# Edge tiles pinned at counted ranks about every 470 edges, chained over runs of blocks

### What is the reference?

```python
def layer(h, src, dst, norm, W, b, g, be):          # twice
    h = h @ W
    h = tanh(segment_sum(h[src] * norm[:, None], dst) + b)
    return layernorm(h) * g + be

x = x + gcn(relu(layernorm(x)))                      # two of layer()
h = relu(layernorm(x))
aggr = segment_sum(relu(h[src] + edge_attr), dst)
x = x + (h + relu(relu((h + aggr) @ W1 + b1) @ W2 + b2))   # the last relu is over the second product
```

### What does the change do?

A run of edges was up to 1,500 edges of neighbouring blocks, with one counted start. Now the first seven blocks are a chain each and the rest form chains of about 24 x 128 edges; inside a chain a *pin* stands at a fixed node about every 470 expected edges (1,400 in the first seven), and each pin begins a piece of four tiles (twelve). The rank of each pin is counted. A piece starts at the least of its own rank and the starts of the pieces before it in the chain plus their tiles' edges, which a scan on VectorE takes as a running minimum, so no edge is left between pieces. The band of a tile follows from all pins behind it. Counting looks only at the part of the edge list where the pin can lie. The source and destination lists are first copied into one DRAM tensor, so that a piece's two lists come by one DMA; the last 2,048 rows of edge attributes are copied into a padded tensor. The flag also takes in that the starts were not clamped and that the destinations are sorted. The aside that takes the rows moves from block 62 to 90, the flag from 72 to 96.

```diff
-        z, spread = 4.5, 1500
+        z, heads, run, per, gap, far = 4.5, 7, 24, 4, 470.0, 1400.0
...
-        supers, b = [], 0
-        while b < blocks:
-            e = b + 1
-            while e < blocks and before((e + 1) * block) - before(b * block) <= spread:
...
+        chains = [(b, b + 1) for b in range(heads)]
+        while chains[-1][1] < blocks:
+            b = e = chains[-1][1]
+            while e < blocks and (e == b or before(e * block) - before(b * block) < run * part):
                 e += 1
+            chains.append((b, blocks if blocks - e < 4 else e))
+        self.pins, self.tiles_of, self.slot_of, self.bands, self.behind, self.chain_of = [], [], [], {}, [], []
+        self.supers_of = []
         slot = 0
+        for c, (b, e) in enumerate(chains):
             first, stop = b * block, min(e * block, n_nodes)
+            r0, count = before(first), before(stop) - before(first)
+            step, tiles = (far, 3 * per) if e == b + 1 else (gap, per)
+            pins = [first]
+            while True:
+                n = round(node_of(r0 + len(pins) * step) / (2 * slabs)) * 2 * slabs
+                if before(n) - r0 > count - 0.55 * step:
+                    break
+                pins.append(n)
+            at = [before(n) - r0 for n in pins]
+            begin = [j * tiles for j in range(len(pins))]
+            end = max(begin[j] + math.ceil((count - at[j] + z * math.sqrt(count - at[j]) + 2) / part)
+                      for j in range(len(pins)))
+            begin.append(max(end, begin[-1] + 1))
+            pins.append(stop)
+            self.supers_of.append(list(range(len(self.pins), len(self.pins) + len(pins) - 1)))
+            for j in range(len(pins) - 1):
+                t_n = begin[j + 1] - begin[j]
+                if slot // part != (slot + t_n - 1) // part:
+                    slot = -(-slot // part) * part
+                self.pins.append(pins[j])
+                self.tiles_of.append(t_n)
+                self.slot_of.append(slot)
+                self.behind.append(begin[j] * part)
+                self.chain_of.append(c)
+                for t in range(begin[j], begin[j + 1]):
+                    lo = min(node_of(r0 + at[k] + least(part * (t - begin[k]))) for k in range(j + 1))
+                    hi = min(node_of(r0 + at[k] + most(part * (t - begin[k]) + part - 1)) + 1 for k in range(j + 1))
+                    hi = min(pins[j + 1], -(-math.ceil(hi) // (2 * slabs)) * 2 * slabs)
+                    lo = min(max(first, int(lo) // (2 * slabs) * 2 * slabs), hi - 2 * slabs)
+                    self.bands[slot + t - begin[j]] = (lo, hi)
+                slot += t_n
...
+        self.near_end = []
+        for n, t_n in zip(self.pins, self.tiles_of):
+            left = n_edges - before(n)
+            self.near_end.append(left - z * math.sqrt(left) - 2 < part * t_n)
+        wide = part * part
+        self.looked, self.below = [], []
+        for n in self.pins:
+            groups = [(min(lo for lo, _ in some) * block, max(hi for _, hi in some) * block)
+                      for some in (self.spans[t:t + part] for t in range(0, len(self.spans), part))]
+            under = [g for g, (_, hi) in enumerate(groups) if hi <= n]
+            open_ = [g for g, (lo, hi) in enumerate(groups) if lo < n < hi]
+            g0, g1 = (min(open_), max(open_) + 1) if open_ else (len(under) - 1 if under else 0, len(under) if under else 1)
+            self.looked.append((g0, g1))
+            pads = len(groups) * wide - n_edges if g1 == len(groups) else 0
+            self.below.append(g0 * wide + (g1 - g0) * wide / 2 - pads)
+        self.order, self.at, left, tiles, done = [], [], list(range(len(chains))), 0, 0
         total = sum(self.tiles_of)
+        chain_tiles = [sum(self.tiles_of[i] for i in some) for some in self.supers_of]
         while left:
-            i = min(left, key=lambda i: (abs(tiles + self.tiles_of[i] - total * (
-                done + supers[i][1] - supers[i][0]) / blocks), i))
-            left.remove(i)
-            self.order.append(i)
-            tiles, done = tiles + self.tiles_of[i], done + supers[i][1] - supers[i][0]
-            self.at += range(*supers[i])
+            c = min(left, key=lambda c: (abs(tiles + chain_tiles[c] - total * (
+                done + chains[c][1] - chains[c][0]) / blocks), c))
+            left.remove(c)
+            self.order += self.supers_of[c]
+            tiles, done = tiles + chain_tiles[c], done + chains[c][1] - chains[c][0]
+            self.at += range(*chains[c])
...
+                if i == 8:
+                    sp.wait_ge(lin_in, 16 * 3)
+                    sp.wait_ge(src_in, 16 * 6)
+                    for k, tile in enumerate((edge_rows, src_edge)):
+                        sp.dma_start(edges[k].rearrange("(g p e) -> p g e", p=P, e=P), tile[:, :, :]
+                                     ).then_inc(edges_kept, 16)
+                    sp.wait_ge(pool_set, SET_ONES)
+                    sp.dma_start(last_attr[LAST_E:LAST_E + 2 * GROUP, :].rearrange("(p u) d -> p (u d)", u=2 * U), no_attr[:, :]
+                                 ).then_inc(attr_kept, 16)
                 if i >= ring0:
                     k = i - ring0
                     if k == 0:
+                        sp.wait_ge(edges_kept, 16 * 2)
                         sp.wait_ge(dve_part, STARTS)
-                    if k < SUPERS:
-                        t_n, slot = plan.tiles_of[k], plan.slot_of[k]
-                        r = sp.value_load(starts[0:1, k:k + 1], min_val=0, max_val=E - P * t_n)
-                        for to, v, landed in ((dst_rows, dst, dst_in), (src_rows, src, src_in)):
-                            sp.dma_start(to[slot % P:slot % P + t_n, slot // P, :],
-                                         v[ds(r, P * t_n)].rearrange("(t e) -> t e", e=P)).then_inc(landed, 16)
+                    for j in range(2 * k, 2 * k + 2) if k < EARLY else range(k + EARLY, min(k + EARLY + 1, SUPERS)):
+                        t_n, slot = plan.tiles_of[j], plan.slot_of[j]
+                        r = sp.value_load(starts[0:1, j:j + 1], min_val=0, max_val=E)
+                        sp.dma_start(edge_got[slot % P:slot % P + t_n, slot // P, :, :],
+                                     edges[:, ds(r, P * t_n)].rearrange("k (t e) -> t k e", e=P)).then_inc(dst_in, 16)
...
-            for i, (t_n, (b, _)) in enumerate(zip(plan.tiles_of, plan.supers)):
-                pool.memset(cuts[:, i:i + 1], 0.5 - b * BLOCK)
-                last = pool.memset(bound[:, i:i + 1], float(E - P * t_n))
+            for i, n in enumerate(plan.pins):
+                last = pool.memset(cuts[:, i:i + 1], 0.5 - n)
+            last.then_inc(pool_set, 1)
+            pool.memset(zero_row[:, :], 0.0)
+            for i, t_n in enumerate(plan.tiles_of):
+                off = plan.behind[i] + plan.chain_of[i] * APART
+                pool.memset(rank_of[:, i:i + 1], plan.below[i] - off)
+                pool.memset(tiles_behind[:, i:i + 1], float(off))
+                pool.memset(start_lo[:, i:i + 1], float(E - LAST_E if plan.near_end[i] else 0))
+                last = pool.memset(start_hi[:, i:i + 1], float(E if plan.near_end[i] else E - P * t_n))
             last.then_inc(pool_set, 1)
...
             def find_starts():
                 dve.wait_ge(pe_part, RANKED)
                 dve.wait_ge(pool_set, SET_RANKS)
-                dve.tensor_scalar(rank_f[:, :], ps[2][0:1, 0, 0:SUPERS], -0.5, float(E - 2 * P * P), ALU.mult, ALU.add
-                                  ).then_inc(v_step, 1)
+                dve.scalar_tensor_tensor(out=rank_f[:, :], in0=ps[2][0:1, 0, 0:SUPERS], scalar=-0.5, in1=rank_of[:, :],
+                                         op0=ALU.mult, op1=ALU.add).then_inc(v_step, 1)
                 dve.wait_ge(v_step, step.up())
-                dve.tensor_tensor(starts[:, :], rank_f[:, :], bound[:, :], ALU.min).then_inc(dve_part, 1)
+                dve.tensor_tensor_scan(least_f[:, :], zero_row[:, :], rank_f[:, :], float(1 << 23), ALU.add, ALU.min
+                                       ).then_inc(v_step, 1)
+                dve.wait_ge(v_step, step.up())
+                dve.tensor_tensor(start_f[:, :], least_f[:, :], tiles_behind[:, :], ALU.add).then_inc(v_step, 1)
+                dve.wait_ge(v_step, step.up())
+                dve.tensor_tensor(held_f[:, :], start_f[:, :], start_lo[:, :], ALU.max).then_inc(v_step, 1)
+                dve.wait_ge(v_step, step.up())
+                dve.tensor_tensor(held_f[:, :], held_f[:, :], start_hi[:, :], ALU.min).then_inc(v_step, 1)
+                dve.wait_ge(v_step, step.up())
+                dve.tensor_copy(starts[:, :], held_f[:, :]).then_inc(dve_part, 1)
+                dve.scalar_tensor_tensor(out=same_f[:, :], in0=held_f[:, :], scalar=0.0, in1=start_f[:, :], op0=ALU.add,
+                                         op1=ALU.is_equal, accum_out=same_n[:, :])
...
```

(91 more changed lines are left out.)

30 lines of the change are left out of this document (16 added, 14 removed).

### What did one profiled run look like?

The page is one execution under the profiler, slowest core; times in us unless marked ns, Lnnn a source line. Parts: engine busy times, 40 slices in busy tenths (PEclk is TensorE's granted clock), DMA queues, the critical chain, the costliest instruction groups (busy, mean ns, idle before and its releaser), DMA issues.

```text
span 2562.9 us, 51515 instructions
## 1 busy us (share of the span) xinstructions
PE 2065.7 (81%) x15372; PEld 1856.3 (72%) x15372; DVE 2046.5 (80%) x5738; ACT 2023.6 (79%) x5688; POOL 1652.5 (64%) x2852
## 2 busy tenths in 40 slices
PE   5000399999999868888888899962999999999988
PEld 4000399888899867877788788951888888888776
DVE  8858488878788665999999999896778778776665
ACT  4869578888798594888887878584999999987855
POOL 4968777777777717777767566403777767755430
PEclk9999999999999788999999989785999999998969
DMA  3789778888898565466665656443566556554433
GB/s 132 256 300 403 254 242 300 292 267 291 268 303 298 189 225 182 151 195 208 188 200 186 191 181 189 134 142 129 162 181 179 173 177 177 168 163 142 141 104 104
DMA packets 262429, 523.35 MB, mean 204 GB/s; under 512 B 101244, under 2 KB 102544, under 8 KB 262148
## 3 DMA queue, kind: packets, MB, share of 16 engines
q1 hardware_dynamic: 218468, 451.39, 51.6%
q0 software_dynamic: 43680, 68.58, 11.4%
HBM read 324.98 MB, written 194.81 MB: 203 GB/s over the span
## 4 chain that ended last, share of the span: by engine, by line
PE 45%; DVE 27%; POOL 9%; ACT 6%; DMA 5%; issue 5%; SPq 2%; DVEq 0%; ACTq 0%
PE ps L1342 21%; POOL got_f_ L758 8%; DVE hot_ L996 7%; PE ps L1377 7%; PE ps L1387 6%; PE ps L1326 6%; PE ps L1358 5%; DVE stat_a_ L828 4%; DVE stat_b_ L828 4%; DMA got_f_<-table,src_of 3%; DVE rows_f_ L1072 3%; DVE y_f_ L1063 2%; DMA table<-rows_f_ 2%; DVE low_f_ L968 2%; ACT rows_f_ L1149 1%
## 5 line engine op out<-in xcount | busy, mean ns | idle before, releaser
L758 POOL DMA_INDIRECT got_f_<-table,src_of x1365 | 1443.1, 1057 | 749.7 <-issue 369.7
L1342 PE MATMUL ps<-hot_,high_f_ 128*96 128x304 f32 (+46 forms) x3750 | 1002.7, 303 | 151.8 <-DVE hot_ L996 148.8
L1342 PE MATMUL ps<-hot_,low_f_ 128*96 128x304 f32 (+46 forms) x3750 | 973.6, 298 | 0.0
L1342 PEld LDWEIGHTS ps<-hot_,high_f_ 128*96 128x96 f32 (+1 forms) x3750 | 672.7, 179 | 224.0 <-DVE low_f_ L968 111.5
L996 DVE TENSOR_SCALAR hot_<-node_at,dst_of 128x240 fp32r<-128x240 f32 (+36 forms) x1644 | 754.4, 496 | 75.3 <-PE ps L1342 69.8
L1342 PEld LDWEIGHTS ps<-hot_,low_f_ 128*96 128x96 f32 (+1 forms) x3750 | 674.5, 180 | 28.5
L1179 ACT ACTIVATE y_f_<-ps,ds 128x96 f32<-128x96 f32 x1568 | 386.8, 374 | 81.2 <-PE ps L1358 80.1
L1167 ACT COPY z_f_<-ps 97x1024 f32<-97x1024 f32 (+2 forms) x294 | 300.8, 1023 | 168.6 <-PE ps L1342 168.0
L828 DVE BATCH_NORM_STATS2 stat_a_<-y_f_ 128x6 f32<-128x192 f32 x976 | 304.5, 350 | 5.4 <-ACT y_f_ L1179 4.2
L1326 PE MATMUL ps<-ident_f,in_f_ 128*97 128x128 f32 (+1 forms) x1568 | 220.1, 287 | 99.8 <-DMA in_f_<-table 99.8
L1200 ACT ACTIVATE y_f_<-y_f_,shift_a_,rstd_a_ 128x96 f32<-128x96 f32 x784 | 293.3, 506 | 0.0
(11 more groups left out here) (120 smaller groups left out, 2459.0 us busy)
## 6 DMA issues: line engine op xcount, KB each, us to landing
x_f_<-in_x SPq DMA_DIRECT2D x146, 384.0 KB, 5.9
table<-rows_f_ SPq DMA_DIRECT2D x98, 396.0 KB
in_f_<-table SPq DMA_DIRECT2D x98, 396.0 KB
table<-rows_f_ SPq DMA_DIRECT2D x98, 392.0 KB
in_f_<-table SPq DMA_DIRECT2D x98, 392.0 KB
table<-rows_f_ SPq DMA_DIRECT2D x98, 388.0 KB
in_f_<-table SPq DMA_DIRECT2D x98, 388.0 KB
skip<-x_f_ SPq DMA_DIRECT2D x97, 384.0 KB, 4.1
```

The lines of the kernel that those rows point to most:

```text
L758: pool.indirect_dma_start(out=got_f[g][:, u * w:(u + 1) * w], out_offset=None, in_=table[:, :], in_offset=bass.IndirectOffsetOnAxis(ap=src ...
L1342: last = pe.matmul(acc[0:w, h, :].rearrange("m (s p) -> m s p", p=P)[:, :, p0:p0 + pw], part[:, u * wide_w:u * wide_w + w], hot_view(slot, ...
```

### How fast was the old version?

| | |
|---|---|
| time, median of 3 | 2566.18 us |
| profiled execution | 2564.72 us, span 2562.9 us |
| PE / PEld busy | 2065.7 / 1856.3 us |
| VectorE / ScalarE / GpSimd busy | 2046.5 / 2023.6 / 1652.5 us |
| gathers (line 758) | 1365, three passes of 455 tiles |
| edge matmuls (line 1342) | 2 x 3750, four for each pair |
| one-hots (line 996) | 1644 |

### What did the forecast say?

The prediction took TensorE (45%) and VectorE (27%) to lead the chain that ended last; 105 us less in the passes and 20 us more in the first stage net about 85 us, giving 2480 us, range 2415 to 2550 us.

### Faster or slower?

New time over old: 0.9739, so faster.

The kernel after takes 2500.31 us, the median of 4 runs (2496.29 to 2502.15), against 2566.35 us for the kernel before (4 runs): a ratio of 0.9739, 95% interval 0.9722 to 0.9756. It is 66 us faster.

What follows compares the result with a forecast made beforehand.

Steps and rivals of the forecast that it cites:

- a sum of 140 us: All three passes: at most 140 us saved, about 90 us from edge matmuls and some 50 us from one-hots.
- The passes together gain 105 us: All three passes: 105 us counted on out of 140 us at most, as other engines stand close behind.
- the 90 us forecast: Edge matmuls, 21% of the chain (538 us): 17% less, about 90 us.
- a count that the prediction called nearly the same: Tiles, 455: their number was to stay nearly the same, and gathers, one per tile, hardly to fall.
- A wide matmul takes 166 ns and a narrower one 106, so today's mix takes 135 ns and the new one 112: TensorE's edge matmuls: prices from 28 wide and 20 narrower ones, 106 ns looking like a floor; today's 135 ns becomes 112.
- A band narrows from 380 to 250 edges, and with it the matmuls: Edge tiles: a counted pin every 470 edges gives bands of some 250 edges instead of some 380; matmuls narrow likewise.
- A one-hot falls from 496 to 355 ns: VectorE's one-hots, 7% of the chain (179 us): 355 ns each instead of 496 gives back some 50 us.
- Other engines stand close and take part of the gain: Passes: ScalarE busy 136 of 150 us in the third, VectorE 430 of 470 in the second; 140 us becomes 105.
- The prologue grows by 20 us, from the loads of the starts: First stage's issuing queue: about 90 loads of starts at 0.78 us instead of some 35, more small instructions; 20 us added.

### Why was the prediction right in its total and wrong in its parts?

The change made the kernel 66 us faster (2566.35 to 2500.31 us), mainly because the narrower bands cut VectorE's one-hots and TensorE's edge matmuls where those set the pace, in the second and third pass: widening the pieces again, with tiles, pieces and order untouched (the one-hots rose with it from 460 to 497 per pass), took back 24.0 of 38.0 us and 20.3 of 35.9 us there. 2480 us were predicted, from 105 us less in the passes and 20 us more in the prologue, with a range that holds the measured time. That it came so near is partly luck: the 105 us were a guess below a sum of 140 us whose shares and prices were misread, and some of the gain was not in that sum.

- *The passes together gain 105 us.* They gained 90 us: 16.1, 38.0 and 35.9. This is the term that was mis-sized. The step that failed took the matmuls' and one-hots' share of the chain over the whole kernel (21% and 7%) and cut it by one percentage, as if every pass were limited by them. The edge matmuls' part of that chain did fall, from 538 to some 424 us (17%), no less than the 90 us forecast, but the time did not follow: in the first pass they went from 27.2% of the chain (184 us) to 18.0% (119 us), and the pass became 16.1 us shorter. The first pass is limited by GpSimd's gathers: between two of them it never waited over 0.3 us, and 39 more gathers lengthened that pass by 40.6 us and the others by 5 us each. Its 16 us came from 440 tiles in place of 455 at 1.36 us each (21 us less, and a tail 5 us longer), from a count that the prediction called nearly the same.

The chain within the first pass, by line, before and then after:

```profile
by line: PE ps L1342 27.2%; POOL got_f_ L758 23.1%; PE ps L1358 17.0%; DMA got_f_<-table,src_of 8.8%; PE ps L1326 8.0%; issue 7.7%; ACT rows_f_ L1191 3.4%; DVE low_f_ L968 1.3%; ACT y_f_ L1179 1.2%; ACT high_f_ L1212 1.1%; DVE hot_ L996 1.0
by line: POOL got_f_ L831 18.3%; PE ps L1433 18.0%; ACT rows_f_ L1280 14.1%; PE ps L1449 12.8%; issue 8.0%; ACT y_f_ L1268 8.0%; DMA got_f_<-table,src_of 6.2%; PE ps L1417 6.2%; ACT z_f_ L1256 3.8%; ACT high_f_ L1301 2.1%; DVE low_f_ L1057 
```

- *A wide matmul takes 166 ns and a narrower one 106, so today's mix takes 135 ns and the new one 112.* This price was misread. The 28 matmuls at 166 ns have seven widths, 8 to 424 columns, mean 213; the 20 at 106 ns have five, 144 to 272 columns, mean 214. They differ in the granted clock and not in mean width: 0.70 over the first group (0.50 to 0.54 over its first 3 us, then 1.00) and 1.00 over the second. Engines by window (length; busy time and count of PE, PEld, VectorE, ScalarE and GpSimd; clock, DMA share, GB/s), in the kernel before:

```profile
382.53:387.17 4.64, 4.64 (x30) 4.34 (x29) 3.75 (x8) 3.77 (x16) 3.42 (x5) 0.70 0.86 293
396.33:398.45 2.12, 2.12 (x20) 1.92 (x18) 2.12 (x9) 2.12 (x10) 1.64 (x2) 1.00 0.70 179
```

Nor is 106 ns a floor. Between the two groups, at a granted clock of 1.00, matmuls of 16 columns start 0.09 us apart, those of 496 columns 0.23 us (start us, us, what):

```profile
389.77 0.23 PE L1342 MATMUL ps<-hot_,low_f_ 128*96 128x16 f32 x1
389.86 0.23 PE L1342 MATMUL ps<-hot_,high_f_ 128*96 128x16 f32 x1
...
391.30 0.39 PE L1342 MATMUL ps<-hot_,low_f_ 128*96 128x496 f32 x1
391.53 0.39 PE L1342 MATMUL ps<-hot_,high_f_ 128*96 128x496 f32 x1
```

- *A band narrows from 380 to 250 edges, and with it the matmuls.* The edge matmuls of the third pass kept TensorE busy for 344.9 us before (2,500 of them, 138 ns each) and 304.4 us after (2,432, 125 ns each), both at a granted clock of 0.94. The summed width of the pieces fell by 21% (34,706 to 27,298 partitions per pass), not by the third that was reckoned. In five kernels the third pass was TensorE's busy time and 39 to 43 us more: 762 and 801 us before, 722 and 765 after, 744 and 785 with wide pieces, 747 and 789 with all the old amounts, 720 and 762 with only the one-hots of before. With 39 more gathers it was 49 us more (721 and 770).
- *A one-hot falls from 496 to 355 ns.* It fell only to 479 ns, because narrower pieces of one tile fit more often into one one-hot: 460 in place of 548 are written per pass. All one-hots together kept VectorE busy for 18% less (754.4 to 615.6 us), where 28% less was forecast. In the second pass that was 206.9 in place of 254.5 us. Writing 548 again, with narrow pieces, cost 18 us of one-hots there, and the pass grew by 18.5 us in the profile (the whole kernel by 13.3 us, by the medians); the third pass did not notice.
- *Other engines stand close and take part of the gain.* Partly borne out. ScalarE's part of the chain that ended last rose from 6% to 13%, but most of the rise is in the first pass (its two largest lines there went from 4.6% to 22.1% of the chain), whose length the gathers set. No run isolated how much ScalarE withheld in the others.
- *The prologue grows by 20 us, from the loads of the starts.* The size was right: 21.5 us. The cause was half right. With 50 loads added to the kernel before, the prologue grew by 7.1 us; with a load and a copy of 4 KB each, by 35.1 us. In the old queue a load alone mostly found room: between 180 and 240 us its stores took 804 ns each to issue (median), and 326 ns once loads stood between them. Load, copy, store and the read of x together take 2.5 us for a block, where the old queue took 1.8. About 4 us of the 21.5 came before the first store, from other work of the new prologue.
- *Open:* with the old amounts of pieces, width and one-hots at the new tiles and order, the second pass was 791.1 and the third 788.6 us, 9 and 12 us below before. That part comes from fewer tiles and quads or from the order, and was not taken apart; stages that nothing touched moved by up to 7 us.

### What carries over to other kernels?

Cut the trace at stage boundaries before pricing anything: the same line can be the limit in one pass and off the path in the next, and the share of a chain over the whole kernel hides it. Before two groups of instructions are read as a price per width, look up their widths and the granted clock. An engine that shows only short, regular waits between its instructions may be the limit of its stage even when three others are busier (in the first pass GpSimd 483 of 677 us, TensorE 612); giving it a little more work shows it. For a queue that also issues the main transfers, add up everything it does for one block and compare that with what paces the block now: here a load for each block cost 7 us of prologue, a load and a copy 35 us.

### What did the runs show of the hardware?

- A one-hot costs VectorE a fixed 0.23 us and 0.46 ns per element. This comes from the second pass before and after (254.5 us for 548 one-hots and 277,648 elements; 206.9 us for 460 and 218,384), and it gives 227, 243 and 255 us for the three other mixes, which measured 224.9, 245.4 and 254.1 us. By these prices 20 us of the 47.6 us saved came from writing 88 fewer, 27 us from fewer elements. The Trainium skill's page "Perfetto Trace Analysis" (Optimizing Scalar/DVE Operations) puts the busy overhead of a VectorE instruction on SBUF at about 60 ns, and the latency that a profile shows at about twice that; the fixed part here, from busy times, is about four times the 60 ns, and the measurement decides.
- A load of a start into a register of the issuing queue took 765 ns (median of 87, kernel after). The Trainium skill's page "DMA: Bandwidth & Descriptors" (Latency and other measured facts) gives a floor of about 600 ns for such a load; here the median lies above that, and the shortest, 460 ns, below.
- The granted clock of TensorE in the first pass was 0.92 of full speed before and 0.88 after, with busy times of 612 and 587 us, and 0.93 when the pieces were widened again; each is a mean over stretches at 2.4 and at 1.2 GHz. Narrower matmuls went with a lower clock there; why was not tried. In the first pass before, 28 edge matmuls of 213 columns on average took 166 ns each at a mean granted clock of 0.70, and 20 of 214 columns 106 ns each at 1.00.
